# Value projections moved between other TensorE work, other PSUM banks in the tile loop, and the probability multiply on another engine

## What was changed

Value tiles 2 and 3 are projected around the last expert outputs and the turning behind them, tiles 4 to 6 around the end of the gated FFN and the turning of the norm, in half tiles where noted, and tile 7 after the second query projection; `values` takes a list of halves, and its waits stand at its calls. ScalarE's copies follow this order. In the tile loop probabilities are turned in banks 0 and 1, attended outputs are in banks 2 and 3, and projected outputs in bank 2 for tiles 0 to 3 and bank 7 for tiles 4 to 7. The products of probabilities and reciprocal sums are made by POOL for tiles 2 to 7 (`scale`), by VectorE for tiles 0 and 1. POOL issues the first two scatters in the last pass of its loop, ahead of the inverse root of tile 6.

```diff
...
         mx1 = small[:, 140:188].rearrange("p (r h) -> p r h", r=3)
-        sm1, rc1 = small[:, 188:204], small[:, 0:16]
+        sm1, rc1 = small[:, 188:204], small[:, 0:32].rearrange("p (r h) -> p r h", r=2)
         wp2, spare = small[:, 204:205], small[:, 205:206]
...
         q0_ready, k0_summed, bq0_ready, s0_biased = (sem(n) for n in ("q0_ready", "k0_summed", "bq0_ready", "s0_biased"))
+        rc1_ready = sem("rc1_ready")
         s1_max, s0_max, s0_lowered = sem("s1_max"), sem("s0_max"), sem("s0_lowered")
...
+        def out_bank(t):
+
+            return 2 if t < 4 else 7
+
         def rank_at(n):
-            return (6, 0) if n == 0 else (1 + n, 0)
+            return ((6, 0), (0, 0), (1, 0))[n]
...
-            return (6, 4, 0, 2, 0, 0, 0, 0)[t]
+            return (6, 4, 4, 2, 2, 0, 2, 4)[t]
...
+            def scale(t):
+
+                pool.wait_ge(rc1_ready, t - 1)
+                nc.gpsimd.tensor_tensor(sm[:, t % 3], sm[:, t % 3], each(rc1[:, t % 2], S), ALU.mult).then_inc(p1_ready, 1)
+
             def row_inverse_root(t):
...
             for t in range(NT):
+                if t == NT - 1:
+                    pool.wait_ge(blank_stored, 16)
+                    scatter(0, 0, 2)
+                if 2 <= t + 1 < NT:
+                    scale(t + 1)
                 if t >= 1:
...
                     shift(t + 3)
-            pool.wait_ge(blank_stored, 16)
-            scatter(0, 0, 4)
+            scatter(0, 2, 2)
             row_inverse_root(NT - 1)
...
-            def copy_norm(n):
+            def copy_norm(n, h):
                 if n == 1:
                     act.wait_ge(rot_done, 2 * HG)
-                for h in range(2):
-                    act.wait_ge(xnT_made, 2 * n + h + 1)
-                    nc.scalar.copy(xnT[:, 512 * h:512 * h + 512], ps[:, 4 + h]).then_inc(xnT_ready, 1)
-
-            copy_norm(0)
+                act.wait_ge(xnT_made, 2 * n + h + 1)
+                nc.scalar.copy(xnT[:, 512 * h:512 * h + 512], ps[:, 4 + h]).then_inc(xnT_ready, 1)
+
+            copy_norm(0, 0)
+            copy_norm(0, 1)
             act.wait_ge(gate_max, 1)
...
                 nc.scalar.activation(hg[:, g % 2], hb[:, g % 2], ACT.Gelu).then_inc(hg_ready, 1)
+            copy_values(2)
             act.wait_ge(o_done, NG)
             nc.scalar.copy(ob, ps[:, 6:8].rearrange("p a (q d) -> p (a q) d", d=D)).then_inc(ob_ready, 1)
+            copy_values(3)
             act.wait_ge(oE_made, 1)
-            nc.scalar.copy(oE, ps[:, 2].rearrange("p (g d) -> p g d", d=D)).then_inc(oE_ready, 1)
-            for t in range(2, 5):
-                copy_values(t)
-            copy_norm(1)
+            nc.scalar.copy(oE, ps[:, 0].rearrange("p (g d) -> p g d", d=D)).then_inc(oE_ready, 1)
+            copy_values(4)
+            copy_values(5)
+            copy_norm(1, 0)
+            copy_norm(1, 1)
+            copy_values(6)
+            copy_values(7)
...
                         act.wait_ge(o1T_made, t - 1)
-                    nc.scalar.copy(pT[:, t % 2, 4 * k:4 * k + 4], ps[:, 2 + k].rearrange("p (i m) -> p i m", m=P)).then_inc(pT_ready, 1)
+                    nc.scalar.copy(pT[:, t % 2, 4 * k:4 * k + 4], ps[:, k].rearrange("p (i m) -> p i m", m=P)).then_inc(pT_ready, 1)
...
                 act.wait_ge(xrT_made, t + 1)
-                nc.scalar.copy(xrT[:, t], ps[:, 1 if t < 4 else 4, 0:P]).then_inc(xrT_ready, 1)
+                nc.scalar.copy(xrT[:, t], ps[:, 3 if t < 4 else 4, 0:P]).then_inc(xrT_ready, 1)
             exponents(0)
-            copy_values(5)
             exponents(1)
-            copy_values(6)
-            copy_values(7)
             for t in range(NT):
...
                         act.wait_ge(att1_ready, t)
-                    nc.scalar.copy(o1T[:, 4 * h:4 * h + 4], ps[:, h].rearrange("p (c m) -> p c m", m=P)).then_inc(o1T_ready, 1)
+                    nc.scalar.copy(o1T[:, 4 * h:4 * h + 4], ps[:, 2 + h].rearrange("p (c m) -> p c m", m=P)).then_inc(o1T_ready, 1)
                     if t == NT - 1:
...
                 link(nc.vector.reduce_sum(sm1, sm[:, t % 3], AX))
-                link(nc.vector.reciprocal(rc1, sm1))
-                nc.vector.tensor_tensor(sm[:, t % 3], sm[:, t % 3], each(rc1, S), ALU.mult).then_inc(p1_ready, 1)
+                if t < 2:
+                    link(nc.vector.reciprocal(rc1[:, t % 2], sm1))
+                    nc.vector.tensor_tensor(sm[:, t % 3], sm[:, t % 3], each(rc1[:, t % 2], S), ALU.mult).then_inc(p1_ready, 1)
+                else:
+                    dve.wait_ge(p1_ready, t - 1)
+                    nc.vector.reciprocal(rc1[:, t % 2], sm1).then_inc(rc1_ready, 1)
...
                 nc.vector.tensor_copy(xp[t][:, 2 * D:XW], rows[:, SORT_TOKEN + t:SORT_TOKEN + t + 1])
-                nc.vector.tensor_tensor(xp[t][:, D:2 * D], x3[:, t], ps[:, 0, 0:D], ALU.add).then_inc(att1_read, 1)
+                nc.vector.tensor_tensor(xp[t][:, D:2 * D], x3[:, t], ps[:, out_bank(t), 0:D], ALU.add).then_inc(att1_read, 1)
                 dve.wait_ge(att1_read, t + 1)
...
-            def values(t):
-                if t == 0:
-                    pe.wait_ge(bq0_ready, 2)
-                elif t == 1:
-                    pe.wait_ge(s0_biased, 2)
-                elif t == 5:
-                    pe.wait_ge(proj_read, 4 * HG - 1)
-                elif t >= 4:
-                    pe.wait_ge(v1_ready, 3 if t == 4 else t)
-                for u in range(2):
+            def values(t, halves=(0, 1)):
+                for u in halves:
                     for h in range(2):
...
                                  wv[:, 512 * h:512 * h + 512], start=True, stop=True)
-                ins.then_inc(vp_ready, 1)
+                if 1 in halves:
+                    ins.then_inc(vp_ready, 1)
...
             pe.wait_ge(wv_in, 16)
+            pe.wait_ge(bq0_ready, 2)
             values(0)
             keys(1)
+            pe.wait_ge(s0_biased, 2)
             values(1)
...
-            def transpose_norm(n):
-                for h in range(2):
-                    pe.wait_ge(xn_ready, 2 * n + h + 1)
-                    for t in range(4 * h, 4 * h + 4):
-                        ins = tr(ps[:, 4 + h, (t % 4) * P:(t % 4) * P + P], xn3[:, t], ident)
-                    ins.then_inc(xnT_made, 1)
-
+            def transpose_norm(n, h):
+                pe.wait_ge(xn_ready, 2 * n + h + 1)
+                for t in range(4 * h, 4 * h + 4):
+                    ins = tr(ps[:, 4 + h, (t % 4) * P:(t % 4) * P + P], xn3[:, t], ident)
+                ins.then_inc(xnT_made, 1)
             pe.wait_ge(raw_ready, 2)
-            transpose_norm(0)
+            transpose_norm(0, 0)
+            transpose_norm(0, 1)
             pe.wait_ge(xnT_ready, 2)
...
                     keys(7)
+            pe.wait_ge(h_copied, NG)
+            values(2)
             expert_outputs(NG - 1)
+            pe.wait_ge(proj_read, 2 * HG)
+            values(3, (0,))
             pe.wait_ge(ob_ready, 1)
...
             ins.then_inc(oT_made, 1)
+            values(3, (1,))
             pe.wait_ge(oT_ready, 1)
-            pe.wait_ge(proj_read, 2 * HG)
             for g in range(4):
-                ins = tr(ps[:, 2, g * P:g * P + P], oT[:, 4 * g:4 * g + 4].rearrange("p j e -> p (j e)"), ident)
+                ins = tr(ps[:, 0, g * P:g * P + P], oT[:, 4 * g:4 * g + 4].rearrange("p j e -> p (j e)"), ident)
             ins.then_inc(oE_made, 1)
+            pe.wait_ge(v1_ready, 4)
+            values(4, (0,))
             pe.wait_ge(oE_ready, 1)
...
             ins.then_inc(ffn0_ready, 1)
-            for t in range(2, 5):
-                values(t)
-
-
-            transpose_norm(1)
+            values(4, (1,))
+            values(5)
+            pe.wait_ge(v1_ready, 5)
+            values(6, (0,))
+            transpose_norm(1, 0)
+            values(6, (1,))
+            transpose_norm(1, 1)
             pe.wait_ge(wq_in, 16)
...
                     pe.wait_ge(xnT_ready, 3)
-                    pe.wait_ge(v1_ready, 5)
+                    pe.wait_ge(v1_ready, 6)
+                if unit == 2 * HG + 1:
+                    pe.wait_ge(v1_ready, 7)
                 if unit == 3 * HG:
...
                     for i in range(4 * k, 4 * k + 4):
-                        ins = tr(ps[:, 2 + k, (i % 4) * P:(i % 4) * P + P], sm[:, t % 3, 2 * i:2 * i + 2].rearrange("p h j -> p (h j)"), ident)
+                        ins = tr(ps[:, k, (i % 4) * P:(i % 4) * P + P], sm[:, t % 3, 2 * i:2 * i + 2].rearrange("p h j -> p (h j)"), ident)
                     ins.then_inc(pT_made, 1)
...
                     pe.wait_ge(v1_ready, NT)
-                else:
+                    pe.wait_ge(proj_read, 4 * HG)
+                elif t <= 4:
                     pe.wait_ge(att1_read, t)
...
                                 c, at = 64 * (k % 2), m * P + u * S
-                                ins = mm(ps[c:c + 64, h, at:at + S], v1[t][64 * h:64 * h + 64, u * 512 + k * DH:u * 512 + k * DH + DH],
```

(21 more changed lines are left out.)

## The computation

```python
x = x + _L0_xattn_ref(_layernorm(x), ctx, ctx, ...)   # channel attention, 4 heads, global and local
x = x + _L0_ffn_ref(_layernorm(x), gate_w, gate_b, w1, w2)   # 32 experts that choose 8 tokens of a sequence, gelu
x = x + _L1_xattn_ref(_layernorm(x), ctx, ctx, wq, wk, wv, wo)
x = x + _L1_ffn_ref(_layernorm(x), Wr, br, W1, b1, W2, b2)   # 8 experts, argmax routing, relu

# _L1_xattn_ref: 16 heads of 64, rotary position, window of 32
qh, kh = _rope(q @ wq.T), _rope(k @ wk.T)
vh = v @ wv.T
scores = jnp.einsum('bhqd,bhkd->bhqk', qh, kh) * DH ** (-0.5)
scores = jnp.where((j <= i) & (j >= i - W), scores, -1e30)
probs = jax.nn.softmax(scores, axis=-1)
out = jnp.einsum('bhqk,bhkd->bhqd', probs, vh).reshape(b, l, H * DH) @ wo.T
```

## The kernel as it stood

| what | value |
|---|---|
| median of 3 runs | 224.56 us (223.03 to 226.73) |
| profiled execution, own time | 224.14 us |
| its span | 222.3 us |
| TensorE matmul busy | 171.8 us, 77% |
| VectorE busy | 154.6 us, 70% |
| ScalarE busy | 90.8 us, 41% |
| POOL busy | 97.8 us, 44% |
| chain that ended last, by engine | PE 51%, DVE 19%, issue 9%, POOL 8%, ACT 6%, DMA 4% |

### Its profile

How to read it: one execution, slowest core, us unless ns; L and a number is a source line. 1 busy time by engine, 2 the same in 40 slices (tenths; PEclk the granted TensorE clock), 3 DMA queues, 4 the chain that set the end, 5 groups by cost and what they waited for, 6 DMA issues and landing times.

```text
span 222.3 us, 7062 instructions
## 1 busy us (share of the span) xinstructions
PE 171.8 (77%) x2891; PEld 121.2 (55%) x2891; DVE 154.6 (70%) x352; ACT 90.8 (41%) x159; POOL 97.8 (44%) x86
## 2 busy tenths in 40 slices
PE   0699598699984898789977798996884207999990
PEld 0562543245643333245446787886774106999990
DVE  1739899997662465999999879898835431666760
ACT  2757624534422153000545253534451023677740
POOL 6621264465613031999763243234017600155554
PEclk9999999999999599999997999999999655899999
DMA  6999999267978975000000000039702224340000
GB/s 230 404 427 419 424 413 417 88 217 299 437 312 314 387 302 244 4 3 6 3 3 3 3 6 3 3 59 407 300 3 95 75 61 121 105 123 24 25 19 7
DMA packets 7648, 37.77 MB, mean 170 GB/s; under 512 B 1325, under 2 KB 3759, under 8 KB 5053
## 3 DMA queue, kind: packets, MB, share of 16 engines
q1 hardware_dynamic: 6753, 35.75, 41.2%
q0 software_dynamic: 864, 1.58, 2.1%
HBM read 35.74 MB, written 10.59 MB: 208 GB/s over the span
## 4 chain that ended last, share of the span: by engine, by line
PE 51%; DVE 19%; issue 9%; POOL 8%; ACT 6%; DMA 4%; SPq 1%; POOLq 1%; DVEq 0%; ACTq 0%
PE ps L1145 7%; PE ps L1153 6%; PE ps L833 6%; PE ps L1019 5%; PE ps L1083 4%; PE ps L841 3%; PE ps L938 3%; PE ps L956 3%; PE ps L1051 2%; POOL r L323 2%; POOL r L324 2%; DMA cols<-in_cols 2%; PE ps L948 2%; ACT r L411 2%; PE ps L858 2%
## 5 line engine op out<-in xcount | busy, mean ns | idle before, releaser
L378 POOL DMA_INDIRECT out<-r,token x15 | 14.7, 983 | 27.1 <-DVE token L803 17.7
L323 POOL TENSOR_TENSOR r<-r 128x512 f32<-128x512 f32 x12 | 15.3, 1275 | 24.7 <-DVE r L588 24.6
L346 POOL TENSOR_TENSOR r<-r,small 128x1024 f32<-128x1024 f32 x8 | 15.3, 1917 | 14.1 <-DVE small L699 14.1
L808 DVE TENSOR_TENSOR r<-ps,r 128x512 f32<-128x512 f32 x15 | 10.4, 691 | 13.1 <-PE ps L1145 7.3
L1145 PE MATMUL ps<-r 128*128 128x128 f32 x120 | 18.4, 305 | 1.0 <-ACT r L512 1.0
L476 ACT ACTIVATE r<-r 128x1024 f32<-128x1024 f32 x8 | 8.5, 1059 | 23.6 <-POOL r L346 23.6
L587 DVE TENSOR_TENSOR r<-ps,con 128x1024 f32<-128x1024 f32 x12 | 14.6, 1218 | 5.0 <-PE ps L841 4.3
L841 PE MATMUL ps<-xnT,wq 128*128 128x512 f32 x32 | 15.5, 613 | 3.0 <-DVE r L588 2.4
L1145 PEld LDWEIGHTS ps<-r 128*128 128x128 f32 x120 | 16.9, 219 | 1.6 <-ACT r L512 1.6
L833 PE MATMUL ps<-wv,cxT 128*64 128x512 f32 x64 | 16.9, 665 | 1.1 <-ACT r L407 1.1
L1083 PE MATMUL ps<-wo,xnT 128*128 128x128 f32 x128 | 17.0, 288 | 0.9 <-ACT xnT L506 0.7
(11 more groups left out here) (186 smaller groups left out, 372.0 us busy)
## 6 DMA issues: line engine op xcount, KB each, us to landing
r<-in_w SPq DMA_DIRECT2D x16, 1024.0 KB, 12.7
sorted_x<-in_blank SPq DMA_DIRECT2D x1, 8352.5 KB
r<-in_fw SPq DMA_DIRECT2D x2, 2048.0 KB, 10.6
r<-sorted_x SPq DMA_DIRECT2D x15, 128.5 KB, 2.0
x<-in_x SPq DMA_DIRECT2D x1, 512.0 KB, 3.9
cxT<-in_ctxT SPq DMA_DIRECT2D x1, 512.0 KB, 4.7
wk<-in_wk SPq DMA_DIRECT2D x1, 512.0 KB, 5.9
wv<-in_wv SPq DMA_DIRECT2D x1, 512.0 KB, 6.5
```

Source lines behind the costliest of these rows:

```text
L323: nc.gpsimd.tensor_tensor(dst(n, 2 * c), rc[r][:, 0], rs[r][:, 1], ALU.subtract)
L346: nc.gpsimd.tensor_tensor(sm[:, t % 3], sm[:, t % 3], each(mx1[:, t % 3], S), ALU.subtract).then_inc(s1_shifted, 1)
L378: nc.gpsimd.indirect_dma_start(a["out"], bass.IndirectOffsetOnAxis(token[:, b:b + 1], 0), ysb[:, b], None, bounds_check=T - 1, oob_is_err= ...
```

## Measured

New time over old: 1.0085, so slower.

The changed kernel took 225.05 us (median of 26 runs, 222.01 to 227.08), the kernel before 224.24 us beside it (26 runs, 220.27 to 226.73). The ratio is 1.0085, 95% interval 1.0044 to 1.0126: slower by a little, where 218.8 us was forecast. Ratios here are of undisturbed runs, which are few in some comparisons, so that a ratio can differ from that of the medians, and by the same measure the profiled executions of the kernel before, of that kernel with its block ends moved and of the one in which VectorE multiplies all tiles are not undisturbed.

A forecast was written before the change was run, and what follows sets the result against it. Three stretches were taken to set the time: the end of the gated FFN, the tile loop and the late tiles. 1.5 + 2 + 2.3 is 5.8 us, and 224.56 less this is 218.8 us, range 215.4 to 222.2.

The forecast's parts named there:

- moved value projections: End of the gated FFN: value projections moved into TensorE's waits let turning, query projections and rotations start about 1.5 us sooner.
- the faster start of the tile loop: Tile loop, turnings 0 to 3: without VectorE's multiply, early tiles should come at TensorE's 6.44 us pace; 2 us taken.
- outputs in other banks: Late tiles: TensorE's idle ahead of attend, ended by VectorE's read of projected output sharing bank 0, goes; 2.3 us.
- POOL is continuously busy with the rotations, so this is passed on: After the norm's turning: POOL's rotations have no gaps, so the sooner start of about 1.5 us carries through.
- the 2.6 us that were to be won: Turnings 0 to 3: 21.9 us less 19.3 at the later pace, before the forecast cut it to 2 us.
- stops that no engine explains: Tile loop: TensorE stops expected to stay partly, a reason for taking 2 us instead of 2.6.
- a chain through POOL's queue: Tile loop: multiplies wait behind POOL's next shift, six tiles stretch by 1.1 us, about 229.7 us; slower given 0.05.
- Scatters sooner: End of the kernel: issuing two scatters sooner takes little from the end; no size given.

## Looking back

### Why the prediction was wrong

The prediction was 218.8 us with a range of 215.4 to 222.2: 1.5 us from moved value projections, 2 us from the faster start of the tile loop, 2.3 us from outputs in other banks. Measured were 225.05 us against 224.24 before, ratio 1.0085 (1.0044 to 1.0126). Below, scores, turning and attend with a number are TensorE's scores of that tile, its turning of the tile's probabilities, and its products of these with the values.

**The main cause** is that the slow start of the tile loop hung on the arrival of TensorE's instructions and not on VectorE's multiply, so that relieving VectorE did not mend it. TensorE runs its small matmuls faster than its instructions come in. They come in 16 KB transfers, one for 127 matmuls with their weight loads, and TensorE went on 2.2 to 3.0 us after a transfer had started; 128 matmuls of the scores take 1.59 us. Unless longer work stands there, TensorE stops at the end of a block. From turning 0 to turning 3 three such stops took 4.04 us before the change and 4.62 us after it. Moving the block ends by 64 matmuls, with useless matmuls of 32 by 32 ahead of the loop (64 as TensorE counts them) and nothing else changed, took the changed kernel from 225.05 to 220.77 us. Turning 2 then came 4.5 us sooner: 3.0 us less of stops since turning 0, and 1.2 us from TensorE's clock, which came back sooner (1.00 instead of 0.56 from 120 to 124 us). The Trainium skill, page "Runtime: NRT & Kernel Launch", section "Instruction fetch mechanics", says that instructions are refilled in blocks of 16 KiB, 256 instructions, and that the cost of crossing one is mostly hidden. The block's size agrees with these traces (16,384 bytes, 254 instructions and a few others); that the cost is hidden does not hold where blocks are full of small matmuls, with stops of 0.7 to 2.0 us at three block ends before the change and at six after it.

All idle time of TensorE put down to issue, time without a releaser in the profile, grew from 4.2 to 8.9 us between 97 and 170 us, but not all of it cost time. Three new stops, 3.35 us, stand ahead of turning 0, and with the block ends moved TensorE waited there for VectorE instead: turning 0 came at 110.59 us, against 110.67.

**Moved value projections, 1.5 us.** This held where it was looked at: the rotation of queries began 1.31 us sooner. The step "POOL is continuously busy with the rotations, so this is passed on" failed. Tile 7, put between two query projections, left POOL idle for 0.64 us, so that scores 0 gained 0.67 us. VectorE was busy for 97% of the time from 97 to 120 us in either kernel, and 0.45 us was left at its mask of tile 3. The three new stops of 1.19, 0.69 and 1.47 us stand in query projection 14 and scores 1 and 2; before, long value matmuls stood among these scores, and no such stop shows there.

**The clock.** The prediction did not see that those matmuls also kept TensorE's clock up. With them gone, and TensorE standing in the new stops and then waiting for VectorE's mask, the granted clock was 0.78 from 106 to 113 us and 0.50, its level of 1.2 GHz, from 113 to 120 us (1.00 and 0.97 before). With the block ends moved, and waits for VectorE in place of the new stops, it was as low (0.76 and 0.51), so it did not need the stops to fall. The 3.15 us by which turning 0 came sooner were gone at turning 1: TensorE waited 1.45 us for VectorE's mask, and turning 0, scores 3 and attend 0 took 6.47 us of work instead of 4.20. With value tiles 6 and 7 put back among the scores the clock was 1.00 in both stretches, and the kernel took 223.24 us. The Trainium skill, page "TensorE: Matmul & The Clock Gate", Part 1, says of this clock that "the default state is throttled, and activity releases the throttle"; the three traces agree.

**A faster start of the loop, 2 us.** This is the step that failed by most: turning 3 came 1.38 us later, not 2 us sooner. The prediction took the 7.3 us a tile from turning 0 to turning 3, against 6.44 us afterwards, for VectorE's multiply. But in the trace before, TensorE does not wait for VectorE once between these turnings. It stops three times without a releaser, for 4.04 us, more than the 2.6 us that were to be won:

```profile
118.32 0.38 PE L1019 MATMUL ps<-r 32*64 32x64 f32 x17 [2.04 <-issue]
...
127.56 0.91 PE L1051 MATMUL ps<-r 64*64 64x64 f32 x43 [1.34 <-issue]
...
135.43 0.34 PE L1051 MATMUL ps<-r 64*64 64x64 f32 x8 [0.66 <-issue]
```

With only the block ends moved in the kernel before, and VectorE still making all the products, turnings 0 and 3 are 19.33 us apart, three times 6.44 us, with one stop of 1.64 us left:

```profile
115.86 1.09 PE L1030 MATMUL ps<-con,r 128*128 128x128 f32 x8
...
135.19 1.09 PE L1030 MATMUL ps<-con,r 128*128 128x128 f32 x8
```

So the pace that was forecast can be had, but from the instruction stream; with useless long matmuls around scores 2 of the changed kernel the distance is 19.61 us, and the kernel took 220.11 us. The prediction saw "stops that no engine explains", counted on their staying "partly", and did not ask what they were. They stayed as a whole: 1.65 us instead of 2.04 in scores 3, 1.73 instead of 1.34 in attend 1, 1.24 instead of 0.66 in attend 2. Turning 1 could also not gain more than 1.5 us, since the products of tiles 0 and 1 stayed on VectorE, and the latter was ready at 118.31 us. POOL's multiply, 1.90 us each, neither cost nor gave anything that can be told: with VectorE multiplying all tiles again the kernel took 225.46 us. The rival named for a slower kernel, a chain through POOL's queue, was therefore not the reason.

**Outputs in other banks, 2.3 us.** The waits of attend for VectorE are gone, so the reason was right, but the size was not: 1.05 us was gained from turning 5 to turning 6 (5.49 us instead of 6.54) and 0.16 us in the next tile (5.48 instead of 5.64), where turning 7 waited 0.53 us for POOL's multiply, a wait that was not there before.

**Scatters sooner, "little from the end".** They cost. POOL works in order, so the inverse root of tile 6 waited for the second scatter, and from turning 7 to the end of the last output projection it took 10.42 us instead of 8.47. With only the scatters put back it took 8.90 us. The time of that kernel, 224.09 us, has too wide an interval to add anything. The last projection also fell to the lower clock (3.43 us instead of 2.05; granted clock 0.58 from 168 to 172 us, 1.00 before). Afterwards 0.8 us came back; 0.45 us of it is the last inverse root, which started 0.09 us after its variance was ready instead of 0.54.

Together: the stops that relieving VectorE did not touch, waits for VectorE, the lower clock and the scatters ate the gains. With block ends at the same work in both kernels, the changed one is 1.6 us quicker from scores 0 to turning 7 (59.32 to 60.90 us), but its end takes this back: from scores 0 to the end of the last output projection it is 70.74 us against 69.39, and to the last instruction 122.05 against 121.26. The medians of the two are 220.77 and 223.44 us, but on different chips, and the intervals of their ratios to the kernel before overlap (0.978 to 0.9957 and 0.9869 to 1.0083). So a gain of the change as a whole, apart from where the blocks end, is not shown.

What stays open: why attend 7 stopped twice for 0.3 to 0.4 us beside POOL's second scatter, and how the useless long matmuls' gain divides into time for the transfers, clock, and the place of the block ends.

### What to carry to other kernels

A slow stretch is put down to another engine only where the trace shows a wait for it, and idle time that the profile gives no releaser is a cost to be explained before a sum is made: if the stops stand at fixed distances in an engine's instruction stream and each ends 2.2 to 3.0 us after an instruction transfer starts, as here, the engine waits for its own instructions. Long matmuls among many small ones then do two jobs beside their own, they cover these transfers and keep TensorE's clock up, so taking them out "into gaps" can cost more than the gap was worth; a few dozen useless instructions ahead of the stretch is a cheap way to find out how much hangs on where the blocks end. And work put ahead of something short in an in-order queue is paid by whoever waits for the short thing.

### What the runs showed of the hardware that was not expected

- In the loop of the changed kernel an instruction transfer of 16 KB took 0.9 to 1.5 us, with nothing else moving in the two windows looked at, and where TensorE had stopped at a block end, in any of the runs, it continued 2.2 to 3.0 us after the start of one.
- Moving the block ends by 64 matmuls was worth 4.3 us of 225 in the changed kernel (220.77 us), and 1.75 us in the kernel before (223.44 against 225.19 us beside it, with an interval that includes no gain).
- 3.9 us of useless long matmuls among the small ones made the changed kernel 4.9 us faster (220.11 instead of 225.05 us).
